# Block sums and an output bias on TensorE, projections and scores between gathered chunks, and identity products in TensorE's gaps

### What does this kernel compute?

```python
def _L1_attn_ref(x, w_qkv, w_out, b_out, local_bias, global_param, gate):
    qkv = x @ w_qkv
    q, k, v = jnp.split(qkv, 3, axis=-1)
    q, k, v = (to_win(q), to_win(k), to_win(v))
    local = jnp.einsum('bhwnd,bhwmd->bhwnm', q, k) * scale
    local = local + local_bias[None, :, None]
    q_mean = q.mean(axis=2)
    k_mean = k.mean(axis=2)
    global_q = jnp.einsum('hgn,bhnd->bhgd', global_param, q_mean)
    global_scores = jnp.einsum('bhgd,bhmd->bhgm', global_q, k_mean) * scale
    global_bias = global_scores.mean(axis=2)
    scores = local + gate_h * global_bias[:, :, None, None, :]
    thresh = jax.lax.top_k(scores, k_keep)[0][..., -1:]
    scores = jnp.where(scores >= thresh, scores, jnp.float32(-1000000000.0))
    attn = jax.nn.softmax(scores, axis=-1)
    out = jnp.einsum('bhwnm,bhwmd->bhwnd', attn, v)
    return out @ w_out + b_out
...
h = h + _L1_attn_ref(_layernorm(h, axis=-1), ...)
h = h + _L1_ffn_ref(_layernorm(h, axis=-1), ...)
```

### Which lines change?

The sums over the 64-token blocks become products of the normalised tokens with a 128 by 64 matrix (two halves of the identity, added) that accumulate in one bank over the 16 tiles; the output bias becomes a product of a row of ones with the bias row, accumulated onto the output projection. Transposes, projections of queries and keys and the scores of chunk 0 are issued as chunks arrive; the value projections of chunks 0 and 1 go behind the global bias. Products of the identity with itself, written to a bank nobody reads at that time, are put in front of many of TensorE's waits (`busy(n)`: n products). The semaphore of the scatter is split after 12 of its 16 tiles. Cut to its core:

```diff
             xsv, ysv = xs.rearrange("(j p) d -> p j d", p=P), ys.rearrange("(j p) d -> p j d", p=P)
-            sp.wait_ge(s["sc_in"], 16 * TILES)
+            sp.wait_ge(s["sc_in"], 16 * 3 * TPC)
+            sp.wait_ge(s["sc_last"], 16 * TPC)
             sp.dma_start(V[:, 0:8 * D].rearrange("p (j d) -> p j d", d=D), xsv[:, 0:8, :]).then_inc(s["xs_in0"], 16)
...
                 pool.indirect_dma_start(xs, bass.IndirectOffsetOnAxis(ap=slot[:, t:t + 1], axis=0), X[:, t, :],
-                                        None).then_inc(s["sc_in"], 16)
+                                        None).then_inc(s["sc_in"] if t < 3 * TPC else s["sc_last"], 16)
             pool.wait_ge(s["ys_out"], 16 * ((XT + 1) // 2))
...
-            for c in range(CHUNKS):
-                pool.wait_ge(s["xh5_ready"], c + 1)
-                pool.tensor_tensor(H[:, tl(c), :], H[:, tl(c), :], rows_over("bout", TPC), ALU.add).then_inc(s["h3b_ready"], 1)
             def distance(c):
...
-            for c in range(CHUNKS):
+            def tokens_out(c):
                 act.wait_ge(s["t6_done"], c + 1)
-                act.activation(S[5][:, ch(c)], B[c], ACT.Copy).then_inc(s["x2T_ready"], 1)
-            def qkv_out(c):
+                act.activation(S[5][:, ch(c)], B[c if c < 3 else 7], ACT.Copy).then_inc(s["x2T_ready"], 1)
+            def qk_out(c):
                 for k in range(4):
...
+            def v_out(c):
                 for k in range(2):
...
-            qkv_out(0)
-            qkv_out(1)
+            tokens_out(0)
+            qk_out(0)
+            tokens_out(1)
+            qk_out(1)
+            tokens_out(2)
+            act.wait_ge(s["xs_done"], 1)
+            act.activation(xm[:, :], B[6][:, 0:WS], ACT.Copy).then_inc(s["xm_ready"], 1)
+            tokens_out(3)
+            v_out(0)
+            v_out(1)
             exp_out(0)
...
             step(dve.tensor_scalar(gpm[:, :, :], gpm[:, :, :], 1.0 / G1, None, ALU.mult))
+            step(dve.tensor_tensor(twice[:, :], ID[:, 0:WS], ID[:, WS:2 * WS], ALU.add))
             dve.wait_ge(s["w_moe"], 32)
-            dve.wait_ge(s["sc_in"], 16 * TILES)
+            dve.wait_ge(s["sc_in"], 16 * 3 * TPC)
+            dve.wait_ge(s["sc_last"], 16 * TPC)
             for j in range(XT):
...
-            for c in range(CHUNKS):
-                dve.wait_ge(s["x2T_ready"], c + 1)
-                did(dve.tensor_reduce(xmc[:, c, :], S[5][:, ch(c)].rearrange("p (w n) -> p n w", n=WS), AX.X, ALU.add))
-            settle()
-            dve.tensor_reduce(xm[:, :], xmc[:, :, :].rearrange("p c n -> p n c"), AX.X, ALU.add).then_inc(s["xm_ready"], 1)
             dve.wait_ge(s["gm_done"], 1)
-            did(dve.tensor_scalar(qm[:, :, :], B[6][:, 0:2 * WS].rearrange("p (g n) -> p g n", g=2), WS / T, None, ALU.mult))
-            step(dve.tensor_scalar(km[:, :, :], B[6][:, 2 * WS:4 * WS].rearrange("p (g n) -> p g n", g=2), WS / T, None, ALU.mult))
+            did(dve.tensor_scalar(qm[:, :, :], B[4][:, 0:2 * WS].rearrange("p (g n) -> p g n", g=2), WS / T, None, ALU.mult))
+            step(dve.tensor_scalar(km[:, :, :], B[4][:, 2 * WS:4 * WS].rearrange("p (g n) -> p g n", g=2), WS / T, None, ALU.mult))
             step(dve.tensor_tensor(qm[:, :, :], qm[:, :, :], gpm[:, :, :], ALU.mult))
...
             for j in range(4):
-                ins = dve.tensor_tensor(btv[:, j * P:(j + 1) * P], btv[:, j * P:(j + 1) * P], B[j][:, 0:P], ALU.add)
+                ins = dve.tensor_tensor(btv[:, j * P:(j + 1) * P], btv[:, j * P:(j + 1) * P], B[4 + j][:, 0:P], ALU.add)
                 if j < 3:
...
                 dve.wait_ge(s["pr_done"], c + 1)
-                dve.wait_ge(s["h3b_ready"], c + 1)
                 dve.tensor_tensor(H[:, tl(c), :], H[:, tl(c), :], bt4(5), ALU.add).then_inc(s["h3_ready"], 1)
...
+            def busy(n):
+                for _ in range(n):
+                    pe.matmul(B[7][:, 0:P], ID[:, :], ID[:, :], start=True, stop=True)
             pe.wait_ge(s["w_misc"], 32)
+            pe.wait_ge(emb_in[0], 16 * TPC)
+            busy(22)
             channels1(0)
             pe.wait_ge(s["w_rwkv"], 16)
+            busy(22)
             keys1(0)
...
             receptance(0)
+            busy(24)
             mixed_out(0)
+            busy(8)
             keys1(1)
...
             receptance(1)
+            busy(4)
             keys1(2)
...
             receptance(2)
+            busy(6)
             channels2(0)
+            busy(14)
             keys1(3)
...
                 weigh(UNITS - 1, k)
+            busy(2)
             dsum(UNITS - 1)
+            busy(4)
             attended(CHUNKS - 1)
+            busy(2)
             project(CHUNKS - 1)
+            busy(3)
             pe.wait_ge(s["y_ready"], CHUNKS)
...
                 gate_logits(c)
+            busy(3)
             channels3(CHUNKS - 1)
+            busy(3)
             pe.wait_ge(s["tT_ready"], CHUNKS)
...
             pe.wait_ge(s["w_d"], 128)
+            busy(10)
             pe.wait_ge(s["cw_ready"], 1)
...
             pe.wait_ge(s["acc0_ready"], CHUNKS)
+            pe.wait_ge(s["sc_in"], 16 * 3 * TPC)
+            busy(16)
+            pe.wait_ge(s["sc_last"], 16 * TPC)
+            busy(8)
             slots_over(0)
+            busy(3)
             up(0)
...
-            for c in range(CHUNKS):
+            def tokens_over(c):
                 pe.wait_ge(s["xh5_ready"], c + 1)
-                transposes(B[c], lambda t: X[:, c * TPC + t, :], s["t6_done"])
-            def projections(c):
+                for t in range(c * TPC, (c + 1) * TPC):
+                    ins = pe.matmul(B[6][:, 0:WS], X[:, t, :], twice[:, :], start=t == 0, stop=t == TILES - 1)
+                if c == CHUNKS - 1:
+                    ins.then_inc(s["xs_done"], 1)
+                transposes(B[c if c < 3 else 7], lambda t: X[:, c * TPC + t, :], s["t6_done"])
+            def queries_keys(c):
                 pe.wait_ge(s["x2T_ready"], c + 1)
...
                     if k < 2:
-                        if c >= 1:
+                        if c == 1:
+                            pe.wait_ge(s["qk_ready"], k + 3)
+                        if c >= 2:
                             pe.wait_ge(s["v1_ready"], 2 * (c - 1) + k + 1)
-                        if c >= 2:
                             pe.wait_ge(s["pt_ready"], 4 * (c - 2) + 4)
...
+            def window_values(c):
                 wv = wl[:, 4 * P:5 * P]
-                pe.wait_ge(s["qk_ready"], 4 * c + 3)
+                if c == 0:
+                    pe.wait_ge(s["bt_ready"], 1)
+                elif c == 1:
+                    pe.wait_ge(s["v1_ready"], 1)
+                else:
+                    pe.wait_ge(s["qk_ready"], 4 * c + 3)
                 for t in range(TPC):
...
                 ins.then_inc(s["v1_done"], 1)
-                pe.wait_ge(s["qk_ready"], 4 * c + 4)
+                if c == 1:
+                    pe.wait_ge(s["v1_ready"], 2)
+                elif c >= 2:
+                    pe.wait_ge(s["qk_ready"], 4 * c + 4)
                 for t in range(TPC):
...
-            projections(0)
+            pe.wait_ge(emb_in[1], 2 * 16 * TPC)
+            busy(12)
+            tokens_over(0)
+            queries_keys(0)
+            tokens_over(1)
+            queries_keys(1)
+            tokens_over(2)
+            window_scores(0)
+            busy(6)
+            tokens_over(3)
             pe.wait_ge(s["xm_ready"], 1)
+            pe.wait_ge(s["qk_ready"], 8)
             for k in range(4):
-                ins = pe.matmul(B[6][:, k * WS:(k + 1) * WS], wl[:, k * P:(k + 1) * P], xm[:, :], start=True, stop=True)
+                ins = pe.matmul(B[4][:, k * WS:(k + 1) * WS], wl[:, k * P:(k + 1) * P], xm[:, :], start=True, stop=True)
             ins.then_inc(s["gm_done"], 1)
-            projections(1)
+            for _ in range(6):
+                pe.matmul(B[5][:, 0:P], ID[:, :], ID[:, :], start=True, stop=True)
             pe.wait_ge(s["gq_ready"], 1)
+            pe.wait_ge(s["x2T_ready"], CHUNKS)
             for g in range(2):
...
                     r = slice(32 * j, 32 * j + 32)
-                    ins = pe.matmul(B[j][:, g * WS:(g + 1) * WS], gqb[r, g, :], km[r, g, :], start=True, stop=True,
+                    ins = pe.matmul(B[4 + j][:, g * WS:(g + 1) * WS], gqb[r, g, :], km[r, g, :], start=True, stop=True,
                                     tile_position=(32 * j, 0))
...
-            window_scores(0)
+            window_values(0)
+            window_values(1)
             window_scores(1)
             for c in range(CHUNKS):
+                if c == CHUNKS - 1:
+                    busy(12)
                 pe.wait_ge(s["p1_ready"], c + 1)
...
                 if c + 2 < CHUNKS:
-                    projections(c + 2)
+                    queries_keys(c + 2)
+                    window_values(c + 2)
                     window_scores(c + 2)
...
                     gates_in(1)
+                if c == CHUNKS - 1:
```

(26 more changed lines are left out.)

### Where does the old version spend its time?

The page is one execution under the profiler, slowest core; times in us unless marked ns, Lnnn a source line. Parts: engine busy times, 40 slices in busy tenths (PEclk is TensorE's granted clock), DMA queues, the critical chain, the costliest instruction groups (busy, mean ns, idle before and its releaser), DMA issues.

```text
span 932.4 us, 15508 instructions
## 1 busy us (share of the span) xinstructions
PE 734.1 (79%) x5539; PEld 388.5 (42%) x5539; DVE 692.9 (74%) x2233; ACT 454.1 (49%) x889; POOL 169.3 (18%) x172
## 2 busy tenths in 40 slices
PE   0577988999999999999998609906517859589997
PEld 0233433333333343334334509903515645455553
DVE  6886489989999999999941544335799999550665
ACT  1474521878887887888797107703202224132000
POOL 6843120000000001000000150073130433222000
PEclk9789965999999999999999559956657567667999
DMA  3520215511111111111121030110000000100000
GB/s 112 126 31 1 50 38 92 208 30 23 25 23 24 25 27 23 24 24 25 23 64 45 7 98 29 44 43 3 2 0 2 1 2 1 46 1 0 12 12 22
DMA packets 29852, 32.35 MB, mean 35 GB/s; under 512 B 9216, under 2 KB 23312, under 8 KB 28816
## 3 DMA queue, kind: packets, MB, share of 16 engines
q1 hardware_dynamic: 28240, 28.22, 12.1%
q0 software_dynamic: 1536, 3.15, 1.1%
HBM read 16.74 MB, written 5.37 MB: 24 GB/s over the span
## 4 chain that ended last, share of the span: by engine, by line
PE 56%; DVE 27%; POOL 5%; issue 4%; DMA 3%; SPq 2%; ACT 2%; ACTq 0%; DVEq 0%; POOLq 0%
PE banks L1572 14%; PE banks L1559 11%; PE banks L1883 6%; PE banks L1471 5%; DVE s_mq L966 3%; DVE s_normed L1267 3%; DVE s_normed L1273 3%; PE banks L1695 2%; PE banks L1704 2%; PE banks L1361 2%; DVE s_w_rwkv L1276 2%; DVE s_w_rwkv L1262 2%; DVE s_w_rwkv L1270 2%; POOL s_vals L479 2%; POOL slots_in L474 2%
## 5 line engine op out<-in xcount | busy, mean ns | idle before, releaser
L966 DVE TENSOR_REDUCE s_mq<-banks 128x1 f32<-128x512 f32 x512 | 313.5, 686 | 13.6 <-PE banks L1471 11.9
L709 ACT ACTIVATE s_probs<-banks 128x512 f32<-128x512 f32 x344 | 186.4, 596 | 60.7 <-PE banks L1559 44.4
L1471 PE MATMUL banks<-s_kstack,s_qmax 64*128 64x512 f32 x512 | 200.7, 480 | 12.4 <-DVE s_mq L966 10.0
L1559 PE MATMUL banks<-s_qexp,s_kstack 64*128 64x512 f32 x512 | 188.2, 458 | 1.5 <-DMA s_qexp<-slots_out 1.5
L1559 PEld LDWEIGHTS banks<-s_qexp,s_kstack 64*128 64x128 f32 x512 | 77.7, 188 | 107.2 <-ACT s_probs L709 59.7
L1572 PE MATMUL banks<-s_probs,s_vals 128*32 128x256 f32 x1376 | 112.4, 399 | 1.6 <-ACT s_scratch L685 0.4
L709 ACT ACTIVATE s_scratch<-banks 128x512 f32<-128x512 f32 x168 | 91.2, 596 | 18.8 <-PE banks L1559 11.0
L1471 PEld LDWEIGHTS banks<-s_kstack,s_qmax 64*128 64x128 f32 x512 | 83.2, 196 | 32.3 <-DVE s_mq L966 26.4
L1361 PE MATMUL banks<-s_ident,s_scratch 128*128 128x128 f32 x160 | 34.3, 374 | 78.1 <-POOL s_scratch L507 33.7
L1361 PEld LDWEIGHTS banks<-s_ident,s_scratch 128*128 128x128 f32 x160 | 25.6, 192 | 89.7 <-POOL s_scratch L507 34.5
L1883 PE MATMUL banks<-s_vals,s_scratch 128*128 128x512 f32 x128 | 57.5, 608 | 0.0
(11 more groups left out here) (278 smaller groups left out, 1199.1 us busy)
## 6 DMA issues: line engine op xcount, KB each, us to landing
s_scratch<-in_moe_w SPq DMA_DIRECT2D x2, 2048.0 KB, 11.1
slots_in<-in_zrow SPq DMA_DIRECT2D x16, 92.0 KB
slots_out<-s_scratch SPq DMA_DIRECT2D x11, 128.0 KB, 1.8
s_scratch<-in_pe SPq DMA_DIRECT2D x1, 1024.0 KB, 5.0
s_kstack<-s_fill SPq DMA_DIRECT2D x2, 512.0 KB, 9.6
s_qmax<-s_qhi SPq DMA_DIRECT2D x16, 64.0 KB, 2.0
s_qmax<-s_qlo SPq DMA_DIRECT2D x32, 32.0 KB, 2.0
s_qmax<-s_qhi SPq DMA_DIRECT2D x32, 32.0 KB, 2.0
```

The costliest lines, as they stand in the source:

```text
L709: act.activation(prob(m)[:, h, :], ring(score_slot(u, k, h)), ACT.Exp, scale=HD ** -0.5).then_inc(s["ring_out"], 1)
L966: dve.tensor_reduce(mq[:, 2 * t + h, kq:kq + 1], mbank(m), AX.X, ALU.max).then_inc(s["mxr_done"], 1)
L1471: pe.matmul(mbank(m), QM[u % 2][head_rows(h), t * P:(t + 1) * P], KST[head_rows(h), u % PAIRS, kq * CT:(kq + 1) * CT], start=True, stop=Tr ...
L1559: pe.matmul(ring(r), KST[head_rows(h), u % PAIRS, k * P:(k + 1) * P], QE[u % 2][head_rows(h), :], start=True, stop=True, tile_position=(64 ...
```

### How long did it take before?

| | |
|---|---|
| median of 3 runs | 934.12 us (929.56 to 937.16) |
| profiled execution | 934.67 us, span 932.4 us |
| TensorE busy | 734.1 us (79%) |
| VectorE busy | 692.9 us (74%) |
| ScalarE busy | 454.1 us (49%) |
| GpSimd busy | 169.3 us (18%) |
| chain that ended last, by engine | PE 56%, DVE 27%, POOL 5%, issue 4%, DMA 3% |

### Faster or slower?

Faster: a run takes 1.5% less time than it did.

| | before | after |
|---|---|---|
| median | 935.64 us (929.56 to 938.52, 4 runs) | 921.49 us (918.35 to 922.84, 4 runs) |
| ratio | | 0.9848, 95% interval 0.9809 to 0.9887 |
| profiled span | 932.4 us | 921.1 us |
| mean granted clock of TensorE | 0.84 | 0.876 |
| TensorE, VectorE busy | 734.1, 692.9 us | 789.0, 686.0 us |

The account below looks back on a forecast made before the run. The prediction took the hand-over to the first windowed selection and TensorE's half-clock places on the chain as what matters. Its sum was 934 - 10 - 9 - 2 - 1 = 912 us, range 902 to 925.

Parts of the forecast that it names:

- the terms for order and clock: Gains booked at the hand-over (10 us) and where TensorE is on the chain at half clock (9 us counted).
- the bias was booked as a gain only: Last chunk's normalisation on VectorE: without GpSimd's output bias add about 2.5 us return; no price for bias products on TensorE.
- the last transposes and outputs: Late in attention, on TensorE at half clock: full clock wins 2 us.
- the selection would not move: Windowed selection, VectorE's work: its time stays as before.
- The contention at the hand-over: VectorE's last-chunk normalisation, 3.99 us beside GpSimd's bias add against 1.01 later: about 2.5 us return.
- The hand-over: Gathered expert rows to first windowed selection: 10 us gained, though chunk 0's scores and six identity products may cost up to 5.
- The clock: Places with TensorE on the chain at half clock: about 11 us to win, 9 counted since gaps are not all filled.
- The first expert products: Up-projection on TensorE, 3.55 us for 16 instructions at half clock: full clock wins 2 us.
- the gate logits: Gate logits on TensorE, 7.02 us at clock 0.50: full clock wins 3.5 us.
- the combine transposes and the first final block: After the gate logits, on TensorE at half clock: full clock wins 4 us.
- The head and the end of attention: End of attention gives 1 us; the head, mostly VectorE's chain, 1 us after 100 added products take back what they give.
- The strongest way to the other side: 228 identity products in TensorE's order: clock stays low, two fifths outlast gaps, costing 40 us; ends near 950; slower 0.04.

### Why the prediction held in its range, and where it was wrong

The forecast was 912 us, 22 us gained, with a range of 902 to 925; the kernel went from 935.64 to 921.49 us, 14 us. **The measured outcome is two gains and one give-back: the new order of the windowed attention, without identity products and with the bias on GpSimd, took 926.86 us against 934.31 of the kernel before (7.5 us won); with the identity products, which raise TensorE's mean granted clock from 0.838 to 0.880, it took 910.78 (16.1 us won); and with the output bias on TensorE as well, which is the changed kernel, 921.49 (10.7 us given back).** The shares hold for this order of steps and are rough: where the bias stands on TensorE the identity products are worth 11.1 us (932.63 without them), and the kernel before took 934.31 to 935.75 us in these comparisons.

With the bias left to GpSimd the gain was 25 us, more than the 22 forecast. So the terms for order and clock were together a little low, and the time fell into the range because that was wide enough for 10.7 us that nobody had priced; that part is luck. The prediction's sum also takes off 10, 9, 2 and 1 us where its text names 10, 9, 1 and 1: one microsecond has no source, and its own terms give 913.

**The step that failed: the bias was booked as a gain only.** The prediction counted what VectorE wins when GpSimd stops adding the bias (2.5 us), expected the last transposes and outputs to win 2 us through the clock, and said that the selection would not move. It gave the new bias products on TensorE no price. From a mark early in the last chunk's selection to the gate logits the time went from 49.6 to 55.5 us, and the selection stage from 106.4 to 108.2; with the bias left to GpSimd they took 47.7 and 106.4. The four output products of a chunk are eight instructions that took 2.09 us at half clock before; with four one-row products between them they are sixteen instructions and took 5.85. They stand on the chain once per chunk. With the bias on GpSimd the outputs of the last two chunks took 1.16 and 1.17 us instead of 3.40 and 5.85, and the twelve identity products between them 2.68 instead of 4.50. So part of the price is the clock: it fell to 0.50 by 789 us right behind the interleaved products, and stayed at 1.00 at the same place with the bias on GpSimd. A timeline of TensorE in the kernel after shows a pair at full clock, weights (PEld) and products (PE):

```profile
785.01 0.30 PEld L1907 LDWEIGHTS banks<-s_w_l,s_scratch 128*128 128x128 f32 x2 [0.93 <-ACT s_scratch L815]
785.01 0.49 PE L1907 MATMUL banks<-s_w_l,s_scratch 128*128 128x128 f32 x2 [0.69 <-ACT s_scratch L815]
785.43 0.29 PEld L1908 LDWEIGHTS banks<-s_rows,s_fill 1*128 1x128 f32 x2
785.43 0.48 PE L1908 MATMUL banks<-s_rows,s_fill 1*128 1x128 f32 x2
```

A product over one row takes 0.48 us for its two instructions, one over 128 rows 0.49. The Trainium skill (TensorE: Matmul & The Clock Gate, LDWEIGHTS) states for weight loads that the columns count and not the rows; the 0.29 us beside 0.30 us agree. With the bias as one product per chunk, issued ahead of the wait for VectorE, the kernel took 915.02 us and the output products 2.07 us: place and number made the cost, not accumulation; which of the two counts for more was not tried. Why the interleaved instructions are also slower one by one (0.37 us against 0.26 at half clock) stays open; alternating them without a common bank was not tried.

**The contention at the hand-over: seen rightly, worth nothing.** The prediction wanted 2.5 us back from VectorE's normalisation of the last chunk, slowed by GpSimd's bias adds. It fell from 3.99 us to 1.1. With the bias back on GpSimd it took 3.99 us again, and the stretch from the first gather to the first selection stayed at 48.4 us (48.5 with the bias on TensorE). TensorE was not ready for that chunk until some 6 us after the slow normalisation had ended, so the 2.5 us could not return.

**The hand-over: 10 us expected, 8.4 measured** (56.9 to 48.5 us). This is the stretch from the first gather to the first selection, which the new order shortens. The prediction held that the scores of chunk 0 and six identity products in front of the last chunk could cost up to 5 us; with the scores behind that chunk and no identity products there, the stretch took 42.5 us and the kernel 914.51, so they cost 6.0.

**The clock: right in kind, and close in size outside the output stage.** The first expert products went from 3.55 to 2.02 us (a gain of 2 expected), the gate logits from 7.02 to 3.92 (3.5 expected), and all from the first gate logit to the end from 112.8 to 105.1, which leaves 4.6 us for the rest of that stage, the combine transposes and the first final block above all (4 expected). Without any identity product the gate logits took 7.01 us and that stage 113.0. The Trainium skill (TensorE: Matmul & The Clock Gate, The HAM clock gate) says that half rate is the default and activity releases it. The windows of the kernel after agree with the release: identity products run from 810 to 814 us at a mean clock of 0.67, and from 814 to 816 it is 1.00. The head and the end of attention were expected to give 2 us. The five profiled executions with the same identity products there reached the gathers at 601.3 to 605.8 us, the three without any at 604.0, 606.7 and 607.6; 1.5 us of any gain there is that of the first expert products, counted above, and whether there is more cannot be told from this spread.

**The strongest way to the other side did not come about.** It was that the clock stays low and the identity products outlast their waits, at 40 us. Some do stand on the chain (4.50 us ahead of the last chunk's window transposes, 2.43 ahead of its output, some 19 us in all from 500 us on). But without any of them the kernel took 932.63 us, 11.1 more, and without those two groups 919.73, not told apart from 921.49. I had missed the same in an expectation, where leaving out all identity products was to cost 3 to 6 us and cost 11.1.

### What carries over to other kernels?

When an operation moves from an idle engine to one that the chain runs through, price it on the new engine, at the clock that engine has there, and see first whether the old engine's time was on the chain at all. If it must move, issue it ahead of the wait and once per bank. Products whose result nobody reads are worth their place in an in-order queue when what follows at full clock wins more than their overrun; read that from the stage behind them, not from the overrun alone.

### What did the runs show of the hardware that was not expected?

TensorE's clock can fall while the engine has no idle time. In the kernel after, the scores of chunk 0 are 128 products of 32 rows by 64 columns, issued back to back from 633.83 us on, behind 0.8 us without a product (a row gives the stretch in us, its length, what PE, PEld, DVE, ACT and POOL were busy, TensorE's clock, the DMA share and GB/s):

```profile
632.00:634.00 2.00, 1.22 (x15) 1.01 (x16) 1.20 (x5) 0.60 (x1) 0.00 (x0) 1.00 0.00 0
634.00:636.00 2.00, 2.00 (x73) 2.00 (x72) 0.00 (x0) 0.00 (x0) 0.00 (x0) 0.79 0.00 0
636.00:639.00 3.00, 3.00 (x65) 2.88 (x60) 0.00 (x0) 0.00 (x0) 0.00 (x0) 0.50 0.02 5
639.00:642.00 3.00, 3.00 (x15) 3.00 (x16) 0.00 (x0) 0.00 (x0) 0.00 (x0) 0.50 0.00 0
642.00:645.00 3.00, 3.00 (x28) 2.89 (x28) 0.78 (x3) 0.82 (x2) 0.00 (x0) 1.00 0.00 0
```

The clock is 1.00 when they start and 0.50, 1.2 GHz, by 636 us, with TensorE busy from 633.83 on; during the identity products and the last chunk it is back at 1.00 by 642. The same happens at the 128 window products of the last chunk, which run without a gap from 795.87 us: 0.87 from 796 to 800 us, and 0.50 from 800 to 804 although five identity products follow at once. It also happens behind the output products of chunk 2 with their one-row bias products, which run from 785.01 us on: 0.69 from 788 to 790 us, where the kernel with the bias on GpSimd held 1.00 from 783.5 to 794.

The Trainium skill (TensorE: Matmul & The Clock Gate, The HAM clock gate) has the half rate, in its table of the two states, as the default and as what follows idleness. Here the engine was busy before the fall, and the measurement decides. Not every such stage does it: the scores of chunk 1, of the same shape as those of chunk 0, ran from 653.4 to 656.8 us at 1.00. No run changed the size or kind of the products alone, so what in them lets the clock fall is not shown. Where it does fall, what follows pays: in the kernel after, the output projection at half clock; in the kernel with the bias on GpSimd, whose clock was back at 1.00 from 798 us, mostly the five identity products and four transposes in front of it.
